# Narrow attentions of a twelve-block decoder: one maximum and one exponential per pair of heads, each over two neighbouring PSUM banks

**Profile.** One profiled execution on the slowest core, in us unless ns is written; L12 is line 12 of the kernel. 1 busy time (PEld: TensorE's weight loads), 2 busy tenths in 40 slices (PEclk: granted clock), 3 DMA queues, 4 the chain that ended last, 5 costly groups with the idle time before them and its releaser, 6 DMA issues. The chain is left out here.

```text
span 3505.1 us, 60415 instructions
## 1 busy us (share of the span) xinstructions
PE 3141.8 (90%) x23801; PEld 2632.5 (75%) x23801; DVE 1905.0 (54%) x4166; ACT 1713.0 (49%) x3884; POOL 1390.6 (40%) x1098
## 2 busy tenths in 40 slices
PE   6887999999687898898997988799998999889996
PEld 5666888888565455798665877678886888789995
DVE  4765222223566365676563664567775666565554
ACT  4653333232365454454564554356665555535553
POOL 0002344334201465476133331133334333339984
PEclk8999999999899898899998999899999999999997
DMA  1001100000000010343001001110001000036662
GB/s 63 3 11 59 37 19 22 34 1 1 23 3 22 1 49 1 115 155 112 3 3 43 8 1 49 38 49 1 1 1 37 6 4 4 4 110 219 225 183 74
DMA packets 49798, 156.99 MB, mean 45 GB/s; under 512 B 9322, under 2 KB 29438, under 8 KB 37104
## 3 DMA queue, kind: packets, MB, share of 16 engines
q1 hardware_dynamic: 45776, 142.90, 11.9%
q0 software_dynamic: 3744, 10.23, 1.0%
HBM read 142.06 MB, written 10.26 MB: 43 GB/s over the span
## 5 line engine op out<-in xcount | busy, mean ns | idle before, releaser
L1265 POOL TENSOR_TENSOR prob<-prob,inv 128x512 f32<-128x512 f32 x320 | 330.7, 1040 | 457.7 <-DVE inv L1306 447.0
L1164 ACT ACTIVATE prob<-bank,nmax 128x256 f32<-128x256 f32 x640 | 297.2, 475 | 199.4 <-DVE nmax L1300 199.4
L2651 DVE TENSOR_TENSOR product<-bank,silu 128x512 f32<-128x512 f32 x128 | 88.6, 692 | 388.3 <-PE bank L2477 333.4
L2606 POOL TENSOR_TENSOR hL<-product,hH 128x512 fp32r<-128x512 f32 x128 | 165.6, 1294 | 321.5 <-ACT hH L2553 321.5
L2545 ACT ACTIVATE silu<-bank 128x512 f32<-128x512 f32 x128 | 76.5, 598 | 367.5 <-PE bank L2477 367.4
L1300 DVE TENSOR_REDUCE nmax<-bank 128x2 f32<-128x512 f32 x320 | 215.0, 684 | 20.4 <-PE bank L1143 16.0
L2477 PE MATMUL bank<-xH,upH 128*128 128x512 f32 x512 | 201.9, 394 | 6.1 <-POOL upL L2593 6.1
L2477 PE MATMUL bank<-xL,upH 128*128 128x512 f32 x512 | 201.4, 393 | 0.0
L2477 PE MATMUL bank<-xH,upL 128*128 128x512 f32 x512 | 199.8, 390 | 0.0
L2228 DVE TENSOR_REDUCE nmax<-bank 128x2 f32<-128x512 f32 x256 | 164.3, 683 | 49.9 <-PE bank L1800 49.6
L1115 PE MATMUL bank<-W,OT 128*128 128x256 f32 x640 | 154.0, 383 | 27.2 <-ACT OT L1157 27.2
(11 more groups left out here) (552 smaller groups left out, 10897.5 us busy)
## 6 DMA issues: line engine op xcount, KB each, us to landing
W<-in_L_ffn_experts SPq DMA_DIRECT2D x80, 1024.0 KB, 6.7
W<-in_L_ffn_experts SPq DMA_DIRECT2D x8, 1536.0 KB, 8.0
slots_y<-W SPq DMA_DIRECT2D x23, 256.0 KB, 6.1
W<-strips SPq DMA_DIRECT2D x4, 768.0 KB, 8.2
W<-in_L_ffn_experts SPq DMA_DIRECT2D x9, 256.0 KB, 4.8
X<-in_x SPq DMA_DIRECT2D x1, 2048.0 KB, 8.4
cs<-in_ctxT SPq DMA_DIRECT2D x16, 128.0 KB, 2.4
W<-in_L_ffn_experts SPq DMA_DIRECT2D x1, 2048.0 KB, 7.8
```

The costliest lines, as they stand in the source:

```text
L1164: ins = nc.scalar.activation(m_.prob[p % 2][:, e * 512 + j * S:e * 512 + (j + 1) * S], bank(key)[:, j * S:(j + 1) * S], ACT.Exp, bias=m_.n ...
L1265: nc.gpsimd.tensor_tensor(pr, pr, m_.inv[:, slot(p, e):slot(p, e) + 2].unsqueeze(2).to_broadcast([P, 2, S]), ALU.mult)\
L2606: nc.gpsimd.tensor_tensor(m_.hL[:, at], m_.product[s % 2][:, :], m_.hH[:, at].bitcast(F32), ALU.subtract).then_inc(g.h_low.sem, 1)
```

**Old kernel.**

- time, median of 3 runs: 3481.08 us (3474.63 to 3488.11)
- profiled execution's own time: 3506.85 us, its span 3505.1 us
- TensorE busy (matmuls): 3141.8 us, 90% of the span, 23801 matmuls
- VectorE busy: 1905.0 us, 54%, 4166 instructions
- ScalarE busy: 1713.0 us, 49%, 3884 instructions
- GpSimd busy: 1390.6 us, 40%
- maxima of the narrow attentions, L0 and L1: 256 instructions, 164.3 us, mean 683 ns
- exponentials of the narrow attentions into the tiles named probT: 258 instructions, 130.8 us, mean 561 ns

**Computes.**

```python
def narrow_attention(x, Wq, bq, Wk, bk, Wv, bv, Wo, bo):   # x: 8 x 256 x 256, 16 heads of 16
    q, k, v = heads(x @ Wq + bq), heads(x @ Wk + bk), heads(x @ Wv + bv)
    scores = q @ k.T / 4            # L1: + slopes[h] * (j - i);  L2: -inf where j > i, no biases
    out = softmax(scores) @ v
    return merge(out) @ Wo + bo

x = layernorm(x + L0_attn(x));  x = layernorm(x + L0_xattn(x, ctx));  x = layernorm(x + L0_ffn(x))
...                                 # the same for L1, L2 and L3 (L3's attention has heads of 64)
```

**Change tried.** Banks 0 and 1, and banks 2 and 3, become two PSUM tensors of 1024 columns. The pair of heads is now one use of such a tensor: one claim, one signal of filled after the pair's last matmul, one maximum over both banks, one exponential over both banks into a probability tile of 1024 columns (three such tiles in place of six of 512), and in L2 one masking instruction on GpSimd for the pair. The matmuls, their shapes and the order of the steps stay. Of the semaphores of banks 0 to 3 those of banks 0 and 2 carry the pairs.

```diff
@@ -130,7 +130,9 @@
         self.small = sb("small", 80)
         self.ones = sb("ones", P, F32, 1)
         self.rident = sb("rident", P)
-        self.psum = [ctx.enter_context(nc.psum_tensor(f"bank{b}", [P, 512], F32)) for b in range(8)]
+        self.pairs = [ctx.enter_context(nc.psum_tensor(f"banks{b}{b + 1}", [P, 1024], F32)) for b in (0, 2)]
+        self.psum = [p[:, h * 512:(h + 1) * 512] for p in self.pairs for h in range(2)]
+        self.psum += [ctx.enter_context(nc.psum_tensor(f"bank{b}", [P, 512], F32)) for b in range(4, 8)]
 
         self.filled = [sig(f"bank{b}_filled") for b in range(8)]
         self.freed = [sig(f"bank{b}_freed") for b in range(8)]
@@ -1450,7 +1452,7 @@
             return early.enter_context(nc.sbuf_tensor(f"{name}_{g.count}", [rows, cols], dt))
 
         self.V = V
-        self.probT = [sb(f"probT{b}", 512) for b in range(4)]
+        self.probT = [sb(f"probT{b}", 1024) for b in range(2)]
         self.nmax = [sb("nmax0", 48), sb("nmax1", 48)]
         self.nsplit = sb("nsplit", 64, F32R)
         self.nT = sb("nT", S, F32R, 32)
@@ -1484,7 +1486,7 @@
                [W[:, 5120 + k * VC:5120 + (k + 1) * VC] for k in range(3)] + [g.W[(n + 1) % 2][:, 7 * VC:8 * VC] if guest else W[:, 3 * VC:4 * VC]],
                alibi, causal)
 
-    m_.probT += [W[:, 4096:4608], W[:, 4608:5120]]
+    m_.probT.append(W[:, 4096:5120])
     raw = {part: W[:, lay[part][0]:lay[part][0] + 1024].rearrange("p (g c) -> p g c", c=32)[:, :, 0:16] for part in "qk"}
     raw["v"] = W[:, lay["v"][0]:lay["v"][0] + 2 * D]
 
@@ -1551,7 +1553,7 @@
         for s in range(STEPS):
             b, i = pair(s, S_AT)
             if b is not None:
-                u.add(("S", b, 2 * i), 0), u.add(("S", b, 2 * i + 1), 1)
+                u.add(("S", b, i), 0)
             t, i = divmod(s, 8)
             if t < NB:
                 if i in T_STEPS:
@@ -1581,7 +1583,7 @@
                 u.add(("O", b, i // 4), 4)
             b, i = pair(s, T_AT)
             if b is not None:
-                u.add(("ST", b, 2 * i), 2), u.add(("ST", b, 2 * i + 1), 3)
+                u.add(("ST", b, i), 2)
             if one and s == S_AT + 8 * NB:
                 banks += [0, 1]
             for phase, key in ((6, "o"), (5, "p"), (3, "s"), (0, "x"), (0, "v0"), (3, "v1"), (1, "k"), (2, "q")):
@@ -1787,23 +1789,21 @@
                         for r in range(2):
                             freed(pe, ("T", b, i // 4, qk, r))
                 if not causal:
-                    for e in range(2):
-                        claim(("S", b, 2 * i + e))
+                    claim(("S", b, i))
                 for qt in range(2):
                     for e in range(2):
                         h = 2 * i + e
                         lo, hi = rows(h)
                         q = m_.qT[b % 3][lo:hi, i * S + qt * P:i * S + (qt + 1) * P]
                         k = m_.kT[b % 3][lo:hi, i * S:(i + 1) * S]
-                        to = bank(("S", b, h))
+                        to = g.psum[e]
                         if not causal:
                             mm = nc.tensor.matmul(to[:, qt * S:(qt + 1) * S], q, k, start=True, stop=True)
                         elif qt == 0:
                             mm = nc.tensor.matmul(to[:, 0:P], q, k[:, 0:P], start=False, stop=False)
                         else:
                             mm = nc.tensor.matmul(to[:, P:3 * P], q, k, start=False, stop=True)
-                        if qt == 1:
-                            done(("S", b, h), mm)
+                done(("S", b, i), mm)
             t, i = divmod(s, 8)
             if t < NB:
                 if i in T_STEPS:
@@ -1882,16 +1882,14 @@
                 if i % 4 == 1:
                     claim(("O", b, i // 4))
                 to = bank(("O", b, i // 4))
-                for h in range(2 * i - 2, 2 * i + 2):
-                    if causal:
-
-                        pe.wait_ge(g.hidden.sem, g.hidden.base + 16 * b + h + 1)
-                    else:
-                        freed(pe, ("ST", b, h))
+                if causal:
+                    pe.wait_ge(g.hidden.sem, g.hidden.base + 8 * b + i + 1)
+                else:
+                    freed(pe, ("ST", b, i - 1)), freed(pe, ("ST", b, i))
                 for kt in range(2):
                     for h in range(2 * i - 2, 2 * i + 2):
                         lo, c0 = 32 * (h % 4), (h % 8) // 4 * S
-                        pr = m_.probT[(16 * b + h) % 6]
+                        pr = m_.probT[(8 * b + h // 2) % 3][:, h % 2 * 512:(h % 2 + 1) * 512]
                         q0 = P if causal and kt else 0
                         mm = nc.tensor.matmul(to[lo:lo + 32, c0 + q0:c0 + S], m_.V[b % 4][:, (kt * 16 + h) * VW:(kt * 16 + h + 1) * VW],
                                               pr[:, kt * S:(kt + 1) * S - q0], start=(kt == 0), stop=(kt == 1))
@@ -1899,29 +1897,28 @@
                     done(("O", b, i // 4), mm)
             b, i = pair(s + 1, S_AT)
             if causal and b is not None:
+                claim(("S", b, i))
                 for e in range(2):
-                    nc.tensor.matmul(claim(("S", b, 2 * i + e))[:, 0:3 * P], g.identb[:, :], m_.mask3[:, :], start=True, stop=False)
+                    nc.tensor.matmul(g.psum[e][:, 0:3 * P], g.identb[:, :], m_.mask3[:, :], start=True, stop=False)
             b, i = pair(s, T_AT)
             if b is not None:
                 if i == 0:
                     pe.wait_ge(g.max_moved.sem, g.max_moved.base + 64 * (b + 1))
-                for e in range(2):
-                    to = claim(("ST", b, 2 * i + e))
+                claim(("ST", b, i))
                 for kt in range(2):
                     for e in range(2):
                         h = 2 * i + e
                         lo, hi = rows(h)
                         k = m_.kT[b % 3][lo:hi, i * S + kt * P:i * S + (kt + 1) * P]
                         q = m_.qT[b % 3][lo:hi, i * S:(i + 1) * S]
-                        to = bank(("ST", b, h))
+                        to = g.psum[2 + e]
                         if not causal:
                             mm = nc.tensor.matmul(to[:, kt * S:(kt + 1) * S], k, q, start=True, stop=True)
                         elif kt == 0:
                             mm = nc.tensor.matmul(to[:, 0:S], k, q, start=True, stop=True)
                         else:
                             mm = nc.tensor.matmul(to[:, S:S + P], k, q[:, P:S], start=True, stop=True)
-                        if kt == 1:
-                            done(("ST", b, h), mm)
+                done(("ST", b, i), mm)
             one_head(s)
             yield
 
@@ -2029,11 +2026,10 @@
             b, i = pair(s, T_AT)
             if b is not None:
                 wide = 3 * P if causal else 512
-                for e in range(2):
-                    key = ("ST", b, 2 * i + e)
-                    filled(act, key)
-                    nc.scalar.activation(m_.probT[(16 * b + 2 * i + e) % 6][:, 0:wide], bank(key)[:, 0:wide], ACT.Exp)\
-                        .then_inc(g.freed[u.bank(key)].sem, 1)
+                heads = lambda t: t[:, :].rearrange("p (e c) -> p e c", e=2)[:, :, 0:wide]
+                filled(act, ("ST", b, i))
+                nc.scalar.activation(heads(m_.probT[(8 * b + i) % 3]), heads(g.pairs[1]), ACT.Exp)\
+                    .then_inc(g.freed[u.bank(("ST", b, i))].sem, 1)
             one_head(s)
             yield
 
@@ -2077,11 +2073,10 @@
         for s in range(STEPS):
             b, i = pair(s, T_AT)
             if causal and b is not None:
-                for e in range(2):
-                    freed(pool, ("ST", b, 2 * i + e))
-                    diagonal = m_.probT[(16 * b + 2 * i + e) % 6][:, :].rearrange("p (n q) -> p n q", q=P)[:, 0:3:2, :]
-                    nc.gpsimd.affine_select(diagonal, diagonal, [[0, 2], [1, P]], ALU.is_ge, 0.0, base=0, channel_multiplier=-1)\
-                        .then_inc(g.hidden.sem, 1)
+                freed(pool, ("ST", b, i))
+                diagonal = m_.probT[(8 * b + i) % 3][:, :].rearrange("p (e n q) -> p e n q", e=2, q=P)[:, :, 0:3:2, :]
+                nc.gpsimd.affine_select(diagonal, diagonal, [[0, 2], [0, 2], [1, P]], ALU.is_ge, 0.0, base=0, channel_multiplier=-1)\
+                    .then_inc(g.hidden.sem, 1)
             b = at_batch(s, V_AT + 11)
             if b is not None:
                 pool.wait_ge(g.var_ready.sem, g.var_ready.base + b + 1)
@@ -2204,8 +2199,7 @@
             b = at_batch(s, N_AT)
             if b is not None:
                 nm = m_.nmax[b % 2]
-                freed(dve, ("S", b, 14))
-                freed(dve, ("S", b, 15))
+                freed(dve, ("S", b, 7))
                 if causal:
                     three = nm[:, 0:48].rearrange("p (h c) -> p h c", c=3)
                     step(nc.vector.tensor_tensor(three[:, :, 1], three[:, :, 1], three[:, :, 2], ALU.min))
@@ -2217,17 +2211,13 @@
```

(20 more changed lines are left out.)

**Forecast.** TensorE was taken to pace the steps, hiding most savings. About 3 us from 48 waits, perhaps 4 from later VectorE work and perhaps 3 from fewer waits made about 10 us, 0.3%: 3470 us, range 3446 to 3492.

**Outcome.** Change in run time: -0.34%.

The kernel with the change takes 3473.06 us (median of 6 runs, 3467.76 to 3474.85), the kernel before 3481.77 us in the runs beside it: a ratio of 0.9966, 95% interval 0.9954 to 0.9979. That is 0.34% or about 11.8 us faster (7.3 to 16.0). The two medians are 8.7 us apart; the ratio on record gives more than they do, and its interval holds both.

What follows compares the result with a forecast made beforehand.

Steps and rivals of the forecast that it cites:

- 27 x 0.06 + 4 = 5.6 us for the maximum: L0 and L1 score banks: 27 TensorE waits for a maximum give back 0.06 us each, later VectorE work perhaps 4 us.
- 21 x 0.06 = 1.3 us for the exponential: TensorE's 21 waits for an exponential, 14.6 us in all, give back about 0.06 us each.
- fewer waits in TensorE's list: TensorE's instruction list holds fewer waits; perhaps 3 us saved, which the prediction could not price from its rows.
- The price of an instruction: Per pair, two instructions cost 0.22 us beyond columns, one keeps perhaps 0.16; 0.06 us saved on each engine.
- Nearly all in the shadow of TensorE: Three attentions, 192 pairs: 12 us saved on each of VectorE and ScalarE, nearly all hidden behind TensorE's work.
- later work of VectorE that moves up: On the path: later VectorE work also starts earlier, perhaps 4 us more saved.
- The waits: TensorE waits for a maximum, 44.3 us in 27 (L0 and L1), or an exponential, 14.6 us in 21.
- Starting no later: Work starts at the pair's last matmul; two heads' last ones run side by side, so the exponential starts no later.
- its way to a slower kernel: Banks freed only as pairs and costlier two-bank reads add 0.1 us per pair to TensorE's waits: 19 us, 3500 us.
- GpSimd's later masking: L2: masking starts half an exponential later, about 0.4 us, but its products come two steps behind.

**Why the prediction was right in its sum, and which of its terms were off.**

**The sum.** 3470 us were forecast, 0.3% or about 10 us less; 3473.06 were measured, a ratio of 0.9966 (0.9954 to 0.9979), 11.8 us less. The main cause is that one maximum and one exponential over two banks are each 0.06 us shorter than two over one bank, on 192 pairs of heads in the three narrow attentions (L0, L1 and the causal L2), and that about half of these 24 us reaches the end. With the claims and signals of a pair but still two instructions of each kind the ratio was 1.0001 (0.9992 to 1.001); it is the merged instructions, in L2 that of the masking among them, that bring the gain. With the maximum alone taken as a pair the kernel was 0.14% faster (0.04 to 0.24), with the exponential alone 0.20% (0.11 to 0.29), and the two add up to the 0.34% of both. That the forecast came so near is in part luck. Split by its sources it was 27 x 0.06 + 4 = 5.6 us for the maximum, 21 x 0.06 = 1.3 us for the exponential and 3 us for fewer waits in TensorE's list; the runs gave 4.9 us, 7.0 us and nothing that shows. A term about 6 us too small and one about 3 us too large made up for each other in part.

**The price of an instruction was right.** From pairs of 512 and of 384 columns the prediction took 0.22 us for what two instructions cost beyond their columns; that one instruction keeps 0.16 of them, so that 0.06 us are saved per pair on each engine, it put in without a row. The table of the kernel before agrees: one maximum of 512 columns took 683 ns, and less 512 x 1.04 ns for the columns that leaves 0.15 us. Measured: the maxima of a pair fell from 1.287 to 1.223 us, the exponentials from 1.085 to 1.023. The slope over two neighbouring banks stayed that of one: (1.223 - 0.956) / 256 columns is 1.04 ns a column on VectorE, as for the two single ones, (1.287 - 1.021) / 256; on ScalarE it is 0.83 ns both times. The Trainium skill, Vector Engine (DVE) Microarchitecture Reference, section 5.2, gives about 75 ns per VectorE instruction after overlap with its neighbours, and about 98 ns on ScalarE. Here, with operands in PSUM, an instruction saved is worth 64 and 62 ns; the measurement lies below the figures of the Trainium skill on both engines, and it decides.

**"Nearly all in the shadow of TensorE" was wrong.** Of the 12 us saved on each engine the prediction held nearly all to be hidden behind TensorE's work. It let 3 us come from the waits that TensorE shows for these two instructions and 4 more from later work of VectorE that moves up. What the runs show in their place is 4.9 us (1.4 to 8.4) from the maximum's half and 7.0 (3.8 to 10.1) from the exponential's. Lengthening tells the same: four maxima in place of two add 25 us to VectorE and cost 8.4 us (4.9 to 11.9), four exponentials add 24 us to ScalarE and cost 7.7 (4.5 to 10.8). Set against the 12 us that each half saves and the 24 to 25 us that each lengthening adds, between a third and six tenths of the time reaches the end by the middle values, though VectorE is busy for only 54% of the span and ScalarE for 49% (in L0 for 65% and 59%). What the exponential gives beyond TensorE's direct waits for it was left out of the sum altogether.

**"Fewer waits in TensorE's list, perhaps 3 us" was not seen.** With one claim, one filled and one freed signal per pair but still two instructions of each kind the ratio was 1.0001 (0.9992 to 1.001). Freeing the banks only as a pair belongs to that kernel too, and the mask's matmul of L2 waited 10.4 us for it in the trace against 1.9 us before, so a small gain of fewer waits that this takes back isn't shut out.

**The waits were read too large.** The prediction counted 44.3 us in 27 waits of the scores for a maximum and 14.6 us in 21 waits of the products with V for an exponential. The first row holds the idle time of matmuls and of weight loads, which wait for the same thing; of the matmuls alone the waits come to 25.4 us in 18 times. After the change the row stood at 40.3 us in 29, and the matmuls alone at 22.2 us in 17. Two other kernels whose maxima were still two instructions showed 22.8 and 23.1 us in their traces, so the gain isn't to be seen as this one wait growing short. Of the 21 waits in the second row one, of 1.5 us, was for GpSimd's masking, and six waits (3.3 us) for exponentials into the tiles in the weight buffer aren't in it.

**Starting no later was right in L0 and L1 and wrong for one matmul of L2.** The prediction held that work which waits for the pair's last matmul starts no later. The exponential still starts 0.04 us after its scores' last matmul (125.05 + 0.51 to 125.60). But freeing banks only as a pair, which the prediction had as its way to a slower kernel, does bite in L2: the mask's first matmul waited 8.4 us in 17 times for a maximum, before 1.9 us in 3. These 6.5 us more are as much as the feared 0.1 us a pair makes on L2's 64 pairs, though not because a read over two banks costs more. With the maximum alone as a pair it waited 7.4 us, with the exponential alone 1.9 us. Other waits of L2 shrank at the same time: TensorE's idle time there grew by 1.9 us, and the stage came out 1 us longer in the trace. GpSimd's later masking cost next to nothing: the wait for it ahead of the products with V went from 1.5 us to 2.0 us in L2.

**What stays open.** That the lengths of these instructions count is shown; by which way they reach the end is not. The three stages are 7.4 us shorter as stretches of the trace, but TensorE's idle time in them only 2.5 us (span less busy time: 112.5 us before, 110.0 after). The other 4.9 us are in the time that its matmuls take: the granted clock rose from 0.95 to 0.97 in L0, was 0.94 in both in L1, and fell from 0.96 to 0.95 in L2. With four maxima per pair the stages were 9.5 us longer in the trace and TensorE's idle time no more than before (112.0 us); with four exponentials they were 8.6 us longer and the idle time 3.2 us more. The clock differs over all runs as well: its mean was 0.9591 in 8 runs with four maxima against 0.9610 in 31 of the kernel before beside them, and 0.9588 in 12 runs with four exponentials against 0.9611 in 19. A clock lower by 0.002 over 3485 us is, by an estimate from these figures, at most 7 us of TensorE's work at full clock, about as much as the lengthening cost. So a part of what the lengths are worth may come by way of the clock, but not all of it: with the whole change in L0 and L1 alone the mean clock was that of the kernel before (0.9611 in both) and the time 0.28% shorter. One execution's trace can't part the two, as its stages scatter: with the exponential alone as a pair L0 was 1.8 us longer and L1 1.5 us shorter than before, while the kernel was 0.20% faster.

Nor do the intervals rank the maximum against the exponential, or settle L2's share: with L2 left by head the kernel was 0.28% faster (0.17 to 0.39) against 0.34% (0.21 to 0.46) with all three. The masking on GpSimd, which L2 merges along with the exponential, was not run by itself.

**What to carry to other kernels.**

Where several engines hand one small tile from one to the next step after step, an instruction saved on an engine that is busy half of the time is still worth something: here between a third and six tenths of the 0.06 us that it saves, in stages in which TensorE mostly doesn't wait for it. Price it from two widths of the same instruction in the trace and from the length of a single one, and test the share that counts by lengthening as well as by shortening. The Trainium skill, Perfetto Trace Analysis, section "Optimizing Scalar/DVE Operations", says that grouping can help if the engine is saturated, and that breaking up may help where an unsaturated engine leaves bubbles, that is idle gaps, on another. Here neither engine was saturated, and grouping gained 0.34%; breaking up, with parts that raise no signal of their own, cost 0.24% (maxima) and 0.22% (exponentials). A use of two banks as one costs where somebody could have gone on with the first bank: look for waits that were per bank, such as a mask written ahead.

**What the runs showed of the hardware.**

One VectorE or ScalarE instruction reads over two neighbouring PSUM banks at the pace of one bank, 1.223 us for 1024 columns on VectorE and 1.023 us on ScalarE. And an execution can differ by 25 us from others in code that is the same in all: the profiled execution of before took 3506.85 us, where the timed runs took 3474.63 to 3488.11. In its last experts TensorE stood still for 11.4 us in 11 waits that the profile puts to no other engine, the first of them 1.5 us long between matmuls of 0.28 us; then the granted clock fell, to 0.59 in the mean of 25 us, where that of after was 1.00.
